# A fused attention and feed-forward kernel: the values' projection moves between the two transposes of the normalised rows, and the steady order of steps is rewritten

## The diff under test

The step `V+` moves in both lists. In ORDER it went, on TensorE, after the last PV and before the second To; now it goes after the first X2, followed by `S.1+` and the second X2. That exchanges the PSUM banks of To.1, O.1, X2.0 and V among each other: the second X2 now follows the first in the same bank, and the next block's Q.0 follows V. Q.0 itself now opens the body, ahead of L1.0, where it stood after L1.2. `v+` on ScalarE and VectorE comes after `x2.1`. All other steps of ORDER are put in a new order too. No operation is added or taken away.

```diff
@@ PROLOGUE
-    nh.2 V+ W.9 W.10 to.0 PV.6 T.7 F.0 e.7 o.0 S.0+ PV.7 To.1 R.6 F.1 nh.3 kw+ R.7 nm.2 s.0+ kr.0+ n2.0 O.1 nm.3
-    X2.0 X2.1 v+ m.0+ to.1 i.0+ o.1 x2.0 kr.1+ n2.1 rx+ S.1+ lr+ x2.1 s.1+ e.0+ qr.1+ m.1+
+    nh.2 W.9 W.10 to.0 PV.6 T.7 F.0 e.7 o.0 S.0+ PV.7 To.1 R.6 F.1 nh.3 kw+ R.7 nm.2 s.0+ kr.0+ n2.0 O.1 nm.3
+    X2.0 V+ X2.1 m.0+ to.1 i.0+ o.1 v+ x2.0 kr.1+ n2.1 rx+ S.1+ lr+ x2.1 s.1+ e.0+ qr.1+ m.1+
@@ ORDER
-    L1.0 i.1 S.2 L1.1 L1.2 s.2 Q.0+ g.0 p.0 L1.3 l.0 lt+ L1.4 a1.0 a1.1 lc+ S.3 S.4 f.0 e.1 p.1 a1.2 l.1 L1.5 lx+
-    D.0 h.0 l.2 g.1 L1.6 S.5 l.3 h.1 l.4 D.1 l.5 l.6 l.7 a1.3 f.1 g.2 a1.4 i.2 L1.7 i.3 f.2 h.2 i.4 g.3 f.3 g.4 p.2
-    K+ w2.0 h.3 s.3 PV.0 PV.1 f.4 i.5 g.5 f.5 a1.5 L2.0 kw+ L2.1 g.6 L2.2 f.6 g.7 h.4 L2.3 f.7 L2.4 L2.5 a1.6 q.0+
-    S.6 S.7 m.2 L2.6 L2.7 p.3 Q.1+ m.3 h.5 w2.1 D.2 D.3 a1.7 PV.2 PV.3 s.4 h.6 m.4 L3.0 L3.1 b2.0 k+ h.7 e.2 nh.0
-    s.5 w2.2 e.3 L3.2 e.4 a2.0 To.0 a2.1 a2.2 e.5 b2.1 a2.3 a2.4 p.4 m.5 b2.2 b2.3 L3.3 w2.3 b2.4 s.6 s.7 PV.4 b2.5
-    w2.4 w2.5 b2.6 w2.6 b2.7 w2.7 a2.5 a2.6 PV.5 O.0 m.6 m.7 i.6 L3.4 L3.5 nh.1 p.5 kr.0+ D.4 b3.0 nm.0 nm.1 a2.7
-    q.1+ st+ b3.1 b3.2 e.6 L3.6 nh.2 PV.6 to.0 PV.7 o.0 V+ b3.3 w3.0 i.7 To.1 w3.1 e.7 D.5 mv b3.4 L3.7 a3.0 a3.1
-    b3.5 a3.2 nh.3 qw+ O.1 L4.0 S.0+ D.6 b3.6 L4.1 p.6 a3.3 p.7 S.1+ nm.2 n2.0 nm.3 w3.2 a3.4 a3.5 v+ D.7 b3.7 a3.6
-    kr.1+ X2.0 to.1 sy o.1 s.0+ n2.1 w3.3 a3.7 m.0+ x2.0 qr.0+ qr.1+ i.0+ X2.1 x2.1 rx+ e.0+ L4.2 y.0 z.0 z.1
-    L4.3 s.1+ m.1+ lr+
+    g.0 Q.0+ lt+ f.0 L1.0 s.2 a1.0 g.1 L1.1 S.2 i.1 D.0 p.0 l.0 a1.1 S.3 L1.2 e.1 p.1 l.1 L1.3 L1.4 L1.5 l.2 a1.2
+    L1.6 S.4 f.1 l.3 h.0 l.4 l.5 S.5 L1.7 g.2 a1.3 l.6 i.2 lc+ h.1 PV.0 f.2 K+ PV.1 h.2 g.3 l.7 i.3 i.4 a1.4 p.2 D.1
+    L2.0 h.3 L2.1 L2.2 f.3 w2.0 s.3 L2.3 g.4 i.5 w2.1 f.4 g.5 f.5 g.6 a1.5 f.6 S.6 L2.4 L2.5 a1.6 g.7 w2.2 f.7 h.4
+    L2.6 w2.3 m.2 L2.7 m.3 s.4 lx+ p.3 a1.7 h.5 p.4 h.6 m.4 k+ mv s.5 b2.0 h.7 Q.1+ q.0+ e.2 S.7 e.3 e.4 PV.2 w2.4
+    nh.0 PV.3 kw+ L3.0 m.5 a2.0 b2.1 D.2 L3.1 w2.5 a2.1 nm.0 b2.2 L3.2 b2.3 To.0 w2.6 a2.2 a2.3 e.5 w2.7 PV.4 L3.3
+    i.6 a2.4 b2.4 O.0 a2.5 D.3 a2.6 b2.5 p.5 a2.7 s.6 b2.6 b2.7 D.4 PV.5 m.6 st+ nm.1 L3.4 s.7 b3.0 L3.5 m.7 nh.1
+    b3.1 L3.6 e.6 e.7 q.1+ b3.2 o.0 PV.6 kr.0+ PV.7 L3.7 i.7 S.0+ To.1 w3.0 b3.3 p.6 to.0 b3.4 b3.5 p.7 L4.0 D.5
+    nh.2 D.6 qw+ O.1 a3.0 w3.1 D.7 a3.1 L4.1 nh.3 b3.6 qr.0+ a3.2 a3.3 w3.2 X2.0 nm.2 s.0+ n2.0 nm.3 b3.7 o.1 w3.3
+    n2.1 a3.4 a3.5 a3.6 to.1 sy i.0+ a3.7 x2.0 m.0+ rx+ qr.1+ V+ x2.1 v+ kr.1+ y s.1+ S.1+ X2.1 m.1+ z.0 e.0+ L4.2
+    lr+ z.1 L4.3
```

## What the kernel has to compute

```python
# x, ctx: (64, 128, 256)
def attn(q, k, v):                                   # per head h of 16, D = 16
    scores = (q @ Wq[h]) @ (k @ Wk[h]).T / sqrt(D)   # causal mask, softmax over keys
    return concat_h(softmax(scores) @ (v @ Wv[h])) @ Wo.T + bo
def ffn(x):
    h = silu(x @ w1.T * s1) * (x @ w2.T * s2)
    h = gelu(h @ h1.T * h1_s); h = gelu(h @ h2.T * h2_s)     # exact gelu
    return h @ w3.T * w3_s
x = x + tanh(g_xattn) * attn(layernorm(x), ctx, ctx)
x = x + tanh(g_ffn) * ffn(layernorm(x))
```

## Where the time went without the edit

| | |
|---|---|
| time, median of 3 runs | 1775.59 us (1774.92 to 1776.16) |
| profiled execution: its time, and its span | 1775.41 us, 1773.3 us |
| TensorE matmuls busy | 1715.1 us (97%) |
| VectorE busy | 1317.5 us (74%) |
| ScalarE busy | 1313.8 us (74%) |
| GpSimd busy | 1092.5 us (62%) |
| mean busy share of the 16 DMA engines, most slices | four tenths |

### Profiler output for the unedited kernel

The page is one execution under the profiler, slowest core; times in us unless marked ns, Lnnn a source line. Parts: engine busy times, 40 slices in busy tenths (PEclk is TensorE's granted clock), DMA queues, the critical chain, the costliest instruction groups (busy, mean ns, idle before and its releaser), DMA issues.

```text
span 1773.3 us, 39570 instructions
## 1 busy us (share of the span) xinstructions
PE 1715.1 (97%) x11078; PEld 1471.3 (83%) x11078; DVE 1317.5 (74%) x2774; ACT 1313.8 (74%) x3022; POOL 1092.5 (62%) x1645
## 2 busy tenths in 40 slices
PE   4599999999999999999999999999999999999999
PEld 3488888888888888888888888888888888888878
DVE  4777877777777777777777777777777777777765
ACT  3677777777777778777778777778777778777774
POOL 3567556567656567656567656667656667656652
PEclk8599999999999999999999999999999999999999
DMA  8544444544444544444444444444444544444420
GB/s 299 186 123 119 124 136 136 142 119 118 121 133 136 142 124 115 123 130 136 142 128 115 118 130 136 142 130 114 116 133 133 145 131 115 115 133 130 131 55 19
DMA packets 362539, 229.29 MB, mean 129 GB/s; under 512 B 274704, under 2 KB 332304, under 8 KB 360976
## 3 DMA queue, kind: packets, MB, share of 16 engines
q1 hardware_dynamic: 360352, 217.14, 44.3%
q10 hardware_dynamic: 2160, 11.81, 1.7%
HBM read 113.53 MB, written 41.94 MB: 88 GB/s over the span
## 4 chain that ended last, share of the span: by engine, by line
PE 89%; DVE 3%; issue 2%; ACT 1%; POOL 1%; DVEq 0%; POOLq 0%; ACTq 0%
PE ffn L1031 68%; PE work L971 12%; PE pv L1022 3%; PE s_bank L1006 2%; PE work L1145 2%; DVE x L785 1%; DVE x2n L799 1%; DVE stats L788 1%; PE s_bank L1031 1%; PE work L1031 1%; ACT probs L871 0%; DVE moments L791 0%; PE pv L1031 0%; DVEq L262 0%; POOL hb L553 0%
## 5 line engine op out<-in xcount | busy, mean ns | idle before, releaser
L1031 PE MATMUL ffn<-hb,W 128*128 128x512 f32 x2008 | 495.3, 399 | 0.4 <-POOL hb L553 0.3
L1031 PE MATMUL ffn<-ha,W 128*128 128x512 f32 x2008 | 470.1, 391 | 0.3 <-POOL ha L548 0.3
L698 DVE TENSOR_REDUCE full<-ffn 128x256 f32<-128x512 f32 x502 | 342.5, 687 | 168.7 <-PE ffn L1031 164.3
L1031 PEld LDWEIGHTS ffn<-ha,W 128*128 128x128 f32 x2008 | 370.8, 188 | 77.5 <-POOL ha L548 0.7
L1031 PEld LDWEIGHTS ffn<-hb,W 128*128 128x128 f32 x2008 | 367.7, 188 | 79.6 <-POOL hb L553 7.3
L871 ACT ACTIVATE probs<-probs,exp_bias 128x128 f32<-128x128 f32 x1024 | 320.8, 390 | 41.8 <-POOL exp_bias L516 40.7
L508 POOL TENSOR_TENSOR p_parts<-probs,p_parts 128x512 f16<-128x512 f32 x256 | 298.5, 1166 | 20.5
L553 POOL TENSOR_TENSOR hb<-full,hb 128x256 fp32r<-128x256 f32 x256 | 187.4, 737 | 111.8 <-ACT full L889 103.8
L889 ACT ACTIVATE full<-full,cols 128x256 f32<-128x256 f32 x512 | 253.1, 494 | 0.0
L1031 PE MATMUL ffn<-x2T_hi,W 128*128 128x256 f32 x1004 | 251.8, 287 | 1.2 <-DVE full L691 0.6
L1031 PE MATMUL ffn<-x2T_lo,W 128*128 128x256 f32 x1004 | 248.2, 283 | 0.0
(11 more groups left out here) (126 smaller groups left out, 2502.5 us busy)
## 6 DMA issues: line engine op xcount, KB each, us to landing
k<-k_saved SPq DMA_DIRECT2D x256, 128.0 KB, 2.7
q<-q_saved SPq DMA_DIRECT2D x256, 128.0 KB, 2.8
k_saved<-k_parts SPq DMA_DIRECT2D x32, 512.0 KB, 2.9
q_saved<-q_parts SPq DMA_DIRECT2D x32, 512.0 KB, 2.9
wnat<-in_ffn_w ACTq DMA_DIRECT2D x11, 1024.0 KB, 6.2
xT<-in_x_T SPq DMA_DIRECT2D x32, 256.0 KB, 3.2
cT<-in_ctx_T SPq DMA_DIRECT2D x32, 256.0 KB, 3.4
x_in<-in_x SPq DMA_DIRECT2D x32, 256.0 KB, 3.6
```

Of the source, the lines that this page charges most:

```text
L698: dve.tensor_reduce(full[:, m % 4], src[:].rearrange("p (a t) -> p t a", a=2), AX_X, ALU.add).then_inc(done, 1)
L1031: return pe.matmul(dst, w, h, **flags)
```

## On the chip

New time over old: 1.0127, so slower.

The changed kernel takes 1797.64 us, median of 4 runs (1796.79 to 1798.96), against 1775.26 us before (4 runs, 1773.34 to 1776.16): 1.0127 times as long, 95% interval 1.0115 to 1.0139. It is slower by about 22 us, where 6 us less were forecast.

What follows compares the result with a forecast made beforehand. The prediction took TensorE to bound the steady blocks: some 0.4 us of wait filled a block, 0.2 us of it remaining, times 31, about 6 us less, giving 1769.5 us, with a range of 1762 to 1782.

Steps and rivals of the forecast that it cites:

- 6 us less: Whole kernel: 0.2 us a block remaining as gain, times 31, about 6 us, giving 1769.5 us.
- some 0.4 us at the second transpose of the normalised rows: Steady block, TensorE: some 0.4 us spent waiting for the second half's normalisation; at most 0.4 x 31, about 12 us.
- the change can only win back: Steady blocks: with nothing added or removed, the change can only win back the little that TensorE waits.
- behind the first transpose it fills the wait: Between the two transposes: V, about 1.9 us and independent of the normalisation, fills the wait of some 0.4 us.
- the 1.9 us that the prediction set against the wait: V on TensorE: taken as 7.9/4, about 1.9 us, far more than the wait of some 0.4 us.
- The part given back at Q.0: Block's opening: Q.0 in V's bank and closer L1 tiles give back part of 0.4 us, leaving 0.2 a block.
- the 2.16 us that the prediction read off the row: Second transpose to Q.0: only two L4 tiles, 2.16 us, for ScalarE's copies and VectorE's subtraction, 0.84 us left over.
- Q.0's late input: Q.0, some 3 us earlier, held up 0.8 us a block: net loss 12 us, 1788 us; slower by over 0.2%: 0.20.
- 31 equal blocks: Whole program: the remaining gain of 0.2 us a block counted 31 times, about 6 us.

## Looking back

### Why the prediction was wrong

The main cause of the loss: the stretch from the second output projection to the second transpose of the normalised rows grew by 0.49 us a block, and the steady block by 0.47 (53.02 to 53.49). In the names used here, L1 to L4 are the tiles of the feed-forward network's layers, and V, Q.0 and K the projections of the next block's values, first queries and keys.

**What bounds the block.** The prediction took TensorE for the bound and looked for the little that it waits, some 0.4 us at the second transpose of the normalised rows. That wait was rightly found. From "nothing is added or removed" it went on to "the change can only win back", and this did not follow: a new order can also make waits. The wait is the end of a chain that starts with the second output projection (O.1): VectorE's residual sum and its statistics, GpSimd's power, VectorE's normalisation, then the transpose. TensorE runs through the chain's time only if it has enough other work, and if the chain does not grow.

**The step that failed: "behind the first transpose it fills the wait".** V was held to depend on nothing of the chain, and the chain to stay as it was. V did go in, but the stretch from O.1 to the second transpose grew from 3.90 to 4.39 us, and the transpose waited some 0.58 us instead of 0.36. Both waits are counted from the end of the step ahead. Two parts of the change made the stretch grow; the prediction left out the first and followed the exchange of banks only as far as Q.0, not to the second transpose:

- VectorE's last subtraction of the L3 output came to stand between the statistics and the normalisation. It runs 0.69 us, beside GpSimd's power, which then takes 0.97 us instead of 0.54. With that subtraction moved behind the normalisation and the emptying of the first transpose's bank, and nothing else, the changed kernel took 1784.1 us instead of 1797.6. With it moved to the same place in the kernel before, and nothing else, that one went from 1774.4 to 1784.2 us.
- V took one of the two PSUM banks that the transposes and projections use in turn, so the second transpose follows the first in the same bank and waits until VectorE has emptied it, which stood behind the normalisation. With the bank emptied ahead of the normalisation, and the subtraction left in place, the changed kernel took 1789.2 us.

These two are the main cause. Each was undone by itself: the stretch fell by 0.39 us in the first case and by 0.24 in the second. The two gains must overlap, since together they would bring 4.39 below the 3.8 us of work that TensorE has there, and both together were not tried. With the subtraction moved, some 9 us of loss against the kernel before are left.

**V was not free filling either.** Behind the second output projection, V (1.5 us from its start to the next step's) replaced the first L4 tile and one score step (1.3 us in the changed kernel), which now stand ahead of that projection and cover the copy that it waits for. The work between the projection and the second transpose therefore grew by only about 0.3 us (3.5 to 3.8), by the starts in the two traces, not by the 1.9 us that the prediction set against the wait (7.9/4, nearer 2.0, and busy time, which overlaps the next step).

**The part given back at Q.0: near the forecast in size.** The prediction took 0.2 us a block for Q.0 in V's bank and closer L1 tiles. It set this 0.2 without working it out, so that it came near is partly luck. The two L4 tiles ahead of Q.0 take 2.11 us to its start, where they took 1.99 to the start of L1 before, a loss of 0.12 (the 2.16 us that the prediction read off the row run to a modelled end); L1 itself takes 7.88 us instead of 7.77. In one block VectorE finished with V 2.17 us after the second transpose and Q.0 began at 2.30. Q.0's late input, named as the strongest way to a slower kernel, did not come in the steady blocks: it had landed 1.6 to 2.1 us after the transpose. Only in an early block did it land 2.62 us after it, and Q.0 waited 0.3 us.

**What the prediction did not see.** L2 takes 14.94 us a block instead of 14.65, as it waits for GpSimd's last split of the hidden features. K's projection stands one PV later, ScalarE copies K just before its last copy of those features, and the split follows. In the changed kernel the step behind K starts at 1014.55 us, and the split (L548) ends at 1016.56, when the first L2 tile lacks only its last matmul; the weights of that one wait 0.42 us:

```profile
1012.74 1.97 PE L971 MATMUL work<-cT,aw 128*128 128x256 f32 x8
...
1014.55 0.37 PE L1022 MATMUL pv<-vs,pT 128*128 128x49 bf16 x8
...
1014.76 3.51 PE L1031 MATMUL ffn<-ha,W 128*128 128x512 f32 x13
1014.84 0.60 ACT L863 ACTIVATE k_parts<-work 128x512 fp32r<-128x512 f32 x1 [0.39 <-PE work L971]
1015.33 0.41 ACT L903 ACTIVATE ha<-full 128x256 fp32r<-128x256 f32 x1
...
1015.82 0.74 POOL L548 TENSOR_TENSOR ha<-full,ha 128x256 fp32r<-128x256 f32 x1
...
1016.61 1.45 PEld L1031 LDWEIGHTS ffn<-ha,W 128*128 128x128 f32 x7 [0.42 <-POOL ha L548]
```

With K alone put back ahead of the first PV the kernel took 1793.6 us, and a block 53.33 us, with L2 at 14.84: about a third of L2's loss, and the rest stays open. With Q.0 alone put back behind the third L1 tile the kernel took 1799.4 us and L2 the same 14.94, so Q.0's place, the rival explanation, is not what makes L2 wait. The new order also won something: L3 takes 14.93 us a block instead of 15.17, as its weight loads wait 0.6 us in all for GpSimd's splits (L553) instead of 7.3.

**The ends of the program.** The prediction summed 31 equal blocks. The first L1 starts 5.6 us later in the profile, since the start list puts VectorE's and GpSimd's work on V ahead of the second normalisation; the second transpose there waits 5.2 us once. With that work moved behind it the wait was gone and the first L1 started at 87.97 us instead of 91.28, but the time, 1796.4 us, can't be told from 1797.6. How much of the 22 us the start, the first two and the last two blocks hold is known from one pair of profiles only, about 10 us.

### What to carry to other kernels

A wait at the end of a chain over several engines is filled only if the chain keeps its length: look at what the new order puts beside and between the chain's links on every engine, not only at what it puts in front of the waiting one. Moving a step that takes a buffer from a rotation changes who follows whom in that rotation, and so can add a wait that the list of steps does not show. Compare starts from one fixed step to the next in both traces; here the busy share of TensorE hid a loss of half a microsecond a block.

### What the runs showed of the hardware

GpSimd's power of one column takes 0.53 to 0.55 us elsewhere and 0.97 us when VectorE's subtraction of two tensors in SBUF, 0.69 us long, has begun 0.12 us before it. The minimum, median and maximum of this line (ns) in the kernel before and then in the changed one, where half of the calls meet the subtraction:

```profile
L567 POOL TENSOR_TENSOR rstd<-var_eps,minus_half x64: 537/544/554, 73.2 to 1725.8; 128x1 f32<-128x1 f32 x64
```

```profile
L567 POOL TENSOR_TENSOR rstd<-var_eps,minus_half x64: 530/551/968, 72.9 to 1746.7; 128x1 f32<-128x1 f32 x64
```

A GpSimd product (L526) took 0.70 us instead of 0.40 when another of these subtractions had begun 0.25 us before it. Beside VectorE's sum out of PSUM (L698), begun 0.16 us before them, the power kept its 0.54 us (in the kernel before) and the product its 0.40. The Trainium skill, SBUF — State Buffer, section Who interferes with whom, says that a "DVE instruction with two SBUF inputs contends with a GpSimd instruction that reads SBUF". These traces agree: the power took about 0.43 us longer beside the subtraction, though it touches one element per partition, and ended 0.40 us after it (999.77 against 999.37).
